# Last attention of a fused two-layer model: mixing matmuls on half of the rows each, and V products that alternate between two heads

### What does this kernel compute?

```python
scores = einsum('bhid,bhjd->bhij', q, k) / 8           # q, k rotated
attn_t, kerple_t = scores and kerple with heads last   # (b, i, j, 16) each
combined = concatenate([attn_t, kerple_t], -1)         # 32 channels
hdn = gelu(combined @ w1 + b1)                         # w1: 32 x 32
refined = hdn @ w2 + b2                                # w2: 32 x 16
scores = scores + kerple + refined
weights = softmax(where(causal, scores, -inf))
out = einsum('bhij,bhjd->bhid', weights, v)            # then @ w_o
```

### Which lines change?

Each mixing matmul contracts over only the 64 partitions in which its half of the weights is nonzero: half 0 uses partitions 0 to 63, half 1 uses 64 to 127. Results and destination banks are the same. The V products of the two heads of a pair, which write partitions 0 to 63 and 64 to 127 of one bank, were done head after head, each over all key blocks; now the key block is the outer loop and the two heads alternate inside it. The number of instructions stays.

```diff
+                        f = mixed(ib, g, 0, width(ib, g))
                         for half in range(2):
-                            ins = mm(PS[:, 2 + 2 * (n % 2) + half, 0:width(ib, g)], W["e_mix_scores"][:, P * half:P * (half + 1)],
-                                     mixed(ib, g, 0, width(ib, g)), start=True, stop=True)
+                            rows_of = slice(64 * half, 64 * half + 64)
+                            ins = mm(PS[:, 2 + 2 * (n % 2) + half, 0:width(ib, g)],
+                                     W["e_mix_scores"][rows_of, P * half:P * (half + 1)], f[rows_of, :], start=True, stop=True)
                         ins.then_inc(e_m1, 1)
...
                     for c in range(8):
-                        for a in range(2):
-                            o = PS[64 * a:64 * a + E_HD, 4 + c // 4, P * (c % 4):P * (c % 4 + 1)]
-                            for jb in range(ib + 1):
+                        for jb in range(ib + 1):
+                            for a in range(2):
+                                o = PS[64 * a:64 * a + E_HD, 4 + c // 4, P * (c % 4):P * (c % 4 + 1)]
                                 ins = mm(o, V[:, jb, 2 * c + a, :], probs_T(ib)[:, jb, :, 2 * c + a], start=jb == 0, stop=jb == ib)
```

### Where does the old version spend its time?

The page is one execution under the profiler, slowest core; times in us unless marked ns, Lnnn a source line. Parts: engine busy times, 40 slices in busy tenths (PEclk is TensorE's granted clock), DMA queues, the critical chain, the costliest instruction groups (busy, mean ns, idle before and its releaser), DMA issues.

```text
span 5114.0 us, 56000 instructions
## 1 busy us (share of the span) xinstructions
PE 3947.9 (77%) x19664; PEld 2230.5 (44%) x19664; DVE 2357.7 (46%) x6344; ACT 1703.0 (33%) x3857; POOL 979.2 (19%) x1385
## 2 busy tenths in 40 slices
PE   4688867788677886778866888678886788867888
PEld 2435444354443544435444354443443444434444
DVE  3463534635346443454434544346444454444543
ACT  1224412244122441224412344123441235313253
POOL 1031210311103111032110321104211041110411
PEclk8777977789778897788967889678896788967888
DMA  2101200011000210002100011000110001110011
GB/s 89 14 0 33 39 26 14 0 38 33 26 14 1 41 31 26 14 1 40 30 26 14 3 38 31 26 14 6 36 32 27 10 6 36 32 30 7 6 36 32
DMA packets 94033, 121.90 MB, mean 24 GB/s; under 512 B 22049, under 2 KB 86561, under 8 KB 92322
## 3 DMA queue, kind: packets, MB, share of 16 engines
q1 hardware_dynamic: 89890, 112.72, 10.2%
q0 software_dynamic: 3840, 5.27, 0.6%
HBM read 31.57 MB, written 2.10 MB: 7 GB/s over the span
## 4 chain that ended last, share of the span: by engine, by line
PE 49%; DVE 13%; issue 12%; SPq 8%; ACT 8%; DMA 6%; POOL 3%; POOLq 0%; DVEq 0%; ACTq 0%
SPq L363 7%; PE banks L1401 7%; PE banks L1417 3%; PE banks L1383 3%; PE banks L1445 3%; PE banks L1195 3%; PE banks L1362 2%; PE banks L1363 2%; DMA arena<-mixed_scores 2%; PE banks L1189 2%; DMA e_values<-arena 2%; DMA mixed_scores<-arena 2%; PE banks L1248 2%; PE banks L1236 1%; PE banks L1104 1%
## 5 line engine op out<-in xcount | busy, mean ns | idle before, releaser
L656 ACT ACTIVATE e_hidden<-e_hidden 128x448 f32<-128x448 f32 (+15 forms) x512 | 335.3, 656 | 743.2 <-DVE e_hidden L1008 742.5
L416 POOL TENSOR_TENSOR rstd<-var_plus_eps,constants 128x4 f32<-128x4 f32 x80 | 81.4, 1017 | 2102.0 <-DVE var_plus_eps L766 2102.0
L1008 DVE TENSOR_TENSOR e_hidden<-banks,e_hidden_table 128x448 f32<-128x448 f32 (+15 forms) x512 | 369.0, 721 | 179.1 <-PE banks L1401 177.3
L1401 PE MATMUL banks<-arena,weights_e 128*128 128x256 f32 (+7 forms) x1024 | 364.4, 484 | 57.7 <-DMA arena<-mixed_scores 56.4
L1417 PE MATMUL banks<-e_hidden,weights_e 128*64 128x32 f32 (+15 forms) x2048 | 368.7, 445 | 43.2 <-ACT e_hidden L656 41.3
L486 POOL TENSOR_TENSOR arena<-arena,weights_e 128x160 f32<-128x160 f32 (+7 forms) x256 | 199.3, 778 | 852.2 <-PE banks L1401 851.6
L1401 PE MATMUL banks<-mixed_scores,weights_e 128*128 128x128 f32 (+7 forms) x1024 | 307.0, 438 | 37.4 <-DMA mixed_scores<-arena 31.8
L1104 PE MATMUL banks<-weights_a,x_normed 128*128 128x128 f32 x256 | 78.8, 459 | 286.2 <-DVE x_normed L770 286.2
L1048 DVE TENSOR_TENSOR x<-banks,x 128x128 f32<-128x128 f32 x32 | 9.3, 292 | 595.5 <-PE banks L1452 595.5
L1219 PE MATMUL banks<-e_values,mixed_scores 128*128 128x512 bf16 (+3 forms) x512 | 159.3, 330 | 159.3 <-DMA e_values<-arena 151.7
L1401 PEld LDWEIGHTS banks<-arena,weights_e 128*128 128x128 f32 x1024 | 175.2, 195 | 233.5 <-issue 147.1
(11 more groups left out here) (280 smaller groups left out, 7912.1 us busy)
## 6 DMA issues: line engine op xcount, KB each, us to landing
mixed_scores<-w_proj_dram SPq DMA_DIRECT2D x8, 2560.0 KB, 10.3
arena<-mixed_scores SPq DMA_DIRECT2D x32, 256.0 KB
arena<-mixed_scores SPq DMA_DIRECT2D x32, 240.0 KB
arena<-mixed_scores SPq DMA_DIRECT2D x32, 224.0 KB
arena<-mixed_scores SPq DMA_DIRECT2D x32, 208.0 KB
mixed_scores<-arena SPq DMA_DIRECT2D x32, 192.0 KB
mixed_scores<-arena SPq DMA_DIRECT2D x32, 176.0 KB
mixed_scores<-arena SPq DMA_DIRECT2D x80, 64.0 KB
```

What stands on the lines that cost most here:

```text
L656: A(hid, hid, ACT.Gelu).then_inc(e_gelu, 1)
L1008: V_.tensor_tensor(e_hidden[:, n % 2, :, 0:w], PS[:, k:k + 2, 0:w], e_hidden_table[:, :, at:at + w], ALU.add).then_inc(e_hadd, 1)
L1401: ins = mm(PS[:, 2 + 2 * (n % 2) + half, 0:width(ib, g)], W["e_mix_scores"][:, P * half:P * (half + 1)], mixed(ib, g, 0, width(ib, g)), st ...
```

### How long did it take before?

| what | value |
|---|---|
| time of the profiled execution (its span) | 5114.0 us |
| measured median | 5115.35 us |
| PE busy | 3947.9 us, 77% |
| DVE / ACT / POOL busy | 46% / 33% / 19% |
| chain that ended last | PE 49%, DVE 13%, issue 12%, SP's queue 8%, ACT 8%, DMA 6% |
| L1401, both buffers | 364.4 + 307.0 us busy on PE, 2048 records |
| PE idle before L1401, until a DMA | 56.4 + 31.8 us |

### Faster or slower?

The edit saved 1.5% of the run time.

The changed kernel took 5043.57 us (median of 4 runs, 5035.59 to 5046.35), the kernel before 5120.63 us (5112.52 to 5125.95): a ratio of 0.9845 with a 95% interval of 0.9827 to 0.9863. It is 77 us faster; 290 were forecast, and the time lies outside the range of 4750 to 4940.

The account below looks back on a forecast made before the run. TensorE was taken to bound the kernel where the change acts. Savings of 27 us (mixing) and 12 us (V products) in each of 8 sequences, 312 us, less some 25, gave 4830 us, range 4750 to 4940.

Parts of the forecast that it names:

- the V products: V products with two heads alternating: 0.08 us a record instead of 0.117, saving 12 us a sequence, all on the path.
- two mixing matmuls on different row halves run side by side: Mixing: the two row halves run side by side, so a group of 512 columns saves about 0.9 us of TensorE.
- 27 us a sequence for the mixing: Mixing stages shorten by 9 us in block 3, 7 in block 2, 5 to 6 each in blocks 1 and 0.
- the term for the DMAs: Block 3's last regrouping DMA, issued at 603.6 us, lands some 3 us later; the block ends near 617 instead of 626.
- the rival: the clock: Emptier TensorE gets its lower clock through more of the mixing; kernel ends near 5200 us; slower was given 0.02.
- less 25: Whole kernel: some 25 us taken off the summed gain for latencies between engines and DMA waits that grow.

### Why was the prediction wrong?

**Main cause.** The kernel got 77 us faster (5120.63 to 5043.57 us, ratio 0.9845), not 290. Most of what is missing is in the mixing stages: 216 us were forecast there and 75 came. A mixing stage works through the 16 groups of a block, and each group needs the DMA that has regrouped its scores. Those DMAs brought the groups at nearly the pace at which TensorE used them, and so became the bound as soon as TensorE needed less. In block 3, the widest, a DMA lands every 2.7 us in the changed kernel (10.7 to 11.0 us for four). TensorE needed 2.9 us a group with mixing over 128 rows and needs only some 2.0 us with 64. With DMAs cut to 32 columns the same change of the matmuls (and of the V order) was worth 227 us (5025.35 to 4798.73 us, ratio 0.955); with full DMAs it was worth 77. The second failure, some 85 us, is that of the V products, below.

**Right: two mixing matmuls on different row halves run side by side.** A pair of 512 columns fell from 1.99 to 1.13 us. The prediction took this from the score matmuls, which already used half the rows (0.26 us each). Its 27 us a sequence for the mixing is close to what the stages give without the DMAs' pace: 126.8 to 98.6 us, 28.2 less. That is partly luck, as the 27 had already allowed for the DMAs; block 3 alone gave 11.4 with short DMAs, where 9 were forecast.

**Wrong: the term for the DMAs.** The prediction did name them as a limit, but gave them room that they hadn't. It let the last data of block 3 land 3 us after the last issue (603.6 us in the kernel before) and the block end at 617, some 10 us later. In the changed kernel the last issue was at 558.31 + 40.59 = 598.9 us (start and length of the DMAs' row in SyncE's queue) and the last four groups could begin at 605.38, 6.5 us later; the stage ended at 620.66, 15.3 us after that. With short DMAs, at the full clock, the same four groups took 12.5 us; the rest is the lower clock behind the wait. The kernel before had these rows of the mixing in block 3:

```profile
587.37 1.77 PE L1401 MATMUL banks<-arena,weights_e 128*128 128x448 f32 x4 [1.68 <-DMA arena<-mixed_scores]
...
599.26 1.88 PE L1401 MATMUL banks<-arena,weights_e 128*128 128x480 f32 x4 [1.51 <-DMA arena<-mixed_scores]
...
610.21 1.98 PE L1401 MATMUL banks<-arena,weights_e 128*128 128x512 f32 x4
```

With the landing time of the changed kernel its last data came at 603.6 + 6.5 = 610.1 us (an estimate), and its last four groups began at 610.21: the DMAs had hardly any slack to give. So blocks 2 and 3 gained 2.4 and 2.2 us a sequence, where 7 and 9 were forecast. The wait on DMAs in the profile before (88 us in the launch) was the warning: it came back at the start of most fours of groups, which is how an almost equal second bound looks. After the change it was 169 us.

**Partly right, as the rival: the clock.** The prediction set aside that an emptier TensorE gets its lower clock. It did: 1.00 to 0.81 in block 1, 1.00 to 0.88 in block 2, 0.97 to 0.88 in block 3, and block 1 gained nothing (24.8 to 25.1 us) where 5 to 6 were forecast. The kernel did not get slower for it, as that rival had it (near 5200 us). It isn't the smaller matmuls that do it, since with short DMAs the clock was 1.00 with the same matmuls; it is the longer waits. Matmuls without use in those waits brought it back to 0.96 to 1.00 and the time to 5024.23 us, 19 us less. The rest of what a slow stretch loses is probably hidden in the next wait for a DMA; no run shows that by itself. The Trainium skill, page "TensorE: Matmul & The Clock Gate", section "HAM oscillation — how this bites in real kernels", describes a kernel whose waits for DMAs throttle the engine again and again. This case's trace agrees: 2.08 us behind a wait of 2.99 us, 1.13 us for the same instruction a little later.

**Missed: the wait stands in a queue that also holds ready work.** The mixing of a group is issued ahead of the back-mixing of the group two before it. When it waits for a DMA, back-mixing waits as well, and VectorE runs dry: a wait of 2.99 us on TensorE was one of 5.13 us on VectorE, a part of it the lower clock. With back-mixing put ahead of the mixing in the three places a block where it waits for new DMAs, the changed kernel took 5003.63 us, 40 less; part of this may be the clock, which rose in block 1 from 0.81 to 0.99. Of the 18.8 us a sequence by which the gain with full DMAs fell short of that with short ones (28.2 less 9.4), this order returns 4.9 and the filled waits 2.5; the two were not run together. Some 14 us, 110 in the launch, stay when the order is altered, and by the runs with short DMAs they belong to the full DMAs. Two things were not tried: faster DMAs of full size, and a semaphore for each DMA. The second matters because four DMAs share one, so that the first group of the last four waits for the last DMA, and all four are still to be done when it has landed.

**Wrong: the V products.** The prediction put them at 0.08 us a record when two heads alternate, and the gain at 12 us a sequence, 96 us. Alone, the alternation gave 10 us (5110.79 against 5120.25, ratio 0.9985): 0.114 us in place of 0.117. The step that failed is the comparison with the back-mixing matmuls. Those read adjacent elements; the V products read the probabilities of one head, 64 bytes apart. With adjacent elements the same alternating products went at 0.057 us, and with 32 in place of 64 value columns they stayed at 0.110. So the column halves can run side by side, but at this stride the pair gains almost nothing; whether the two then take turns or each goes at half the pace, no run tells. The Trainium skill, page "SBUF — State Buffer", section "Door 1: The DMA port swizzle (why `[64,N]` ≈ `[32,N]`)", says that accesses which go to a new 16-byte line each time pay a penalty. The trace agrees for TensorE's moving operand where two matmuls alternate: twice the time at 64 bytes. For one head after the other no such price is seen: 0.117 us a record at that stride, and 0.128 (65.7 us for 512 records) in the output projection, which reads 128 adjacent elements, with 128 stationary columns in place of 64.

**The size of the whole.** Forecast: 216 us for the mixing and 96 for V, less 25. Measured: 75 us in the mixing stages, by their lengths, and 10 by the V run, which together are within 10 us of the 77.

### What carries over to other kernels?

Before a stage's bound is relieved, write down the pace of the next one in the same unit (here, in us a group of block 3 before the change: TensorE 2.9, DMA 2.7 to 3.0, VectorE 1.9), and take an almost even pair as the end of the gain. Take landing times from the first instruction that had to wait for the data, not from the time of issue. Where a matmul can wait for a DMA, issue ready work ahead of it; and before packing matmuls side by side, compare the stride of their moving operand with that of the ones that serve as a measure.

### What did the runs show of the hardware?

- Alternating column-half f32 matmuls (64 stationary columns, 128 moving columns) with a moving operand at a stride of 64 bytes take 0.114 us a record, with adjacent elements 0.057; at the stride the alternation of the halves gains 3% over one half after the other (0.117).
- The regrouping DMAs (8 partitions to 128) run at 90 GB/s, and their share of the 16 engines is 0.44 while they run without pause, in this window of the changed kernel:

```profile
573.00:604.00 31.00, 23.50 (x88) 6.37 (x86) 18.64 (x34) 10.40 (x11) 12.32 (x20) 0.89 0.44 90
```

The Trainium skill, page "DMA: Bandwidth & Descriptors", section "Why a DMA increments its semaphore by 16 and not by 1", states that the number of engines is the largest, up to 16, that divides the slowest dimension of both sides. For 8 and 128 partitions that would be 8 of 16, an estimate from that rule. A share of 0.44 would fit it; no run here tells it apart.
